# Reordering the sixteen closing products of a modulated attention and expert block, and splitting one reciprocal in four

## What was changed

The eight sums were started one after the other, each with its b2 product and then its x2 / gb product. Now the eight x2 / gb products come first, each starting its bank, and the eight b2 products follow. The waits for a bank to be free move to the x2 / gb product with the start of the sum; the third sum's also waits for the copy of the transposed gates, since its bank held them. The reciprocal of gb, one VectorE instruction over all four batches after the relu of tile 16, becomes four of one batch each, after the relus of tiles 16 to 19. The product x2 * (1 / gb) of batch b stays after the relu of tile 17 + b.

```diff
--- before.py
+++ after.py
@@ -747,23 +747,25 @@
                     mm = nc.tensor.transpose(BT[1][0:TPB * E, b * P:(b + 1) * P], dense[b][:].rearrange("p t e -> p (t e)"), ident[:])
                 mm.then_inc(S["gT_psum"], 1)
 
-            def start_sum(c):
+            def add_base(c):
+
+                b, half = parts[c]
+                pe.wait_ge(S["base_ok"], b + 1)
+                if c == 2:
+                    pe.wait_ge(S["gT_ok"], 1)
+                if c == 3:
+                    pe.wait_ge(S["xtT_ok"], TILES)
+                if c >= 6:
+                    pe.wait_ge(S["y_ok"], TILES - 1 + (c - 6))
+                product(SUM[c], ident[:], x2[:, b, half].rearrange("p t d -> p (t d)"), last=False)
+
+            def add_b2(c):
 
                 b, half = parts[c]
                 if c == 0:
                     pe.wait_ge(S["gT_ok"], 1)
                     pe.wait_ge(b2_in, 16 * TPB)
-                if c == 3:
-                    pe.wait_ge(S["xtT_ok"], TILES)
-                if c >= 6:
-                    pe.wait_ge(S["y_ok"], TILES - 1 + (c - 6))
-                product(SUM[c], denseT[:, b], b2_blocks[:, half].rearrange("g t d -> g (t d)"), last=False)
-
-            def add_base(c):
-
-                b, half = parts[c]
-                pe.wait_ge(S["base_ok"], b + 1)
-                product(SUM[c], ident[:], x2[:, b, half].rearrange("p t d -> p (t d)"), first=False, last=False)
+                product(SUM[c], denseT[:, b], b2_blocks[:, half].rearrange("g t d -> g (t d)"), first=False, last=False)
 
             def sum_picks(c):
 
@@ -878,8 +880,9 @@
                     gates_transposed()
             second(TILES - 1)
             for c in range(len(parts)):
-                start_sum(c)
                 add_base(c)
+            for c in range(len(parts)):
+                add_b2(c)
             for c in range(len(parts)):
                 sum_picks(c)
 
@@ -1219,12 +1222,12 @@
 
                     dve.wait_ge(S["gT_psum"], 1)
                     nc.vector.tensor_copy(denseT[:].rearrange("g b p -> g (b p)"), BT[1][0:TPB * E, :]).then_inc(S["gT_ok"], 1)
-                if j == 16:
-                    nc.vector.reciprocal(inv_gb[:], modB[:, :, GB]).then_inc(S["inv_ok"], 1)
+                if 16 <= j < 16 + B:
+                    b = j - 16
+                    nc.vector.reciprocal(inv_gb[:, b], modB[:, b, GB]).then_inc(S["inv_ok"], 1)
                 if 17 <= j < 17 + B:
                     b = j - 17
-                    if b == 0:
-                        dve.wait_ge(S["inv_ok"], 1)
+                    dve.wait_ge(S["inv_ok"], b + 1)
                     nc.vector.tensor_tensor(x2[:, b], x2[:, b], inv_gb[:, b:b + 1].broadcast_to([P, TPB, P]),
                                             ALU.mult).then_inc(S["base_ok"], 1)
```

## What the kernel has to compute

```python
x = L0_attn_x                                   # (4, 512, 128)
mod = (_silu(L0_c) @ L0_wmod).reshape(L0_c.shape[0], 6, 1, -1)
sa, ca, ga, sb, cb, gb = (mod[:, i] for i in range(6))
ga = (2 * (ga >= 0) - 1) * jnp.maximum(jnp.abs(ga), 0.25)
gb = (2 * (gb >= 0) - 1) * jnp.maximum(jnp.abs(gb), 0.25)
h = _layernorm(x) * (1 + ca) + sa
x = x + ga * attention(h)
h = _layernorm(x) * (1 + cb) + sb
# experts: gate = softmax(h @ gate_w + gate_b), the 2 best of 8;
#   expert_out[e] = relu(h @ w1[e] + b1[e]) @ w2[e] + b2[e]     (w1: 128x512, w2: 512x128)
#   ffn = sum over the 2 picks of gate * expert_out
x = x + gb * ffn(h)
```

## Baseline

| what | value |
|---|---|
| median of 3 runs | 169.75 us (168.44 to 170.85) |
| the profiled execution's own time | 169.9 us |
| its span in the profile | 168.1 us |
| TensorE matmul busy | 150.3 us, 89% |
| VectorE busy | 110.1 us, 66% |
| ScalarE busy | 86.3 us, 51% |
| GpSimd busy | 87.6 us, 52% |
| chain that ended last | TensorE 80%, VectorE 7%, issue 4%, ScalarE 3%, DMA 3% |

### One profiled run, no edit

One profiled execution on the slowest core, in us unless ns is written; L12 is line 12 of the kernel. 1 busy time (PEld: TensorE's weight loads), 2 busy tenths in 40 slices (PEclk: granted clock), 3 DMA queues, 4 the chain that ended last, 5 costly groups with the idle time before them and its releaser, 6 DMA issues.

```text
span 168.1 us, 4259 instructions
## 1 busy us (share of the span) xinstructions
PE 150.3 (89%) x1192; PEld 136.3 (81%) x1192; DVE 110.1 (66%) x522; ACT 86.3 (51%) x236; POOL 87.6 (52%) x119
## 2 busy tenths in 40 slices
PE   7499798899886956999999999699999999999993
PEld 2267687788775854999999999699999999978893
DVE  6478579687789889935646758997556655610172
ACT  1112672869775462697887555456556566310000
POOL 6212256410877878777777777535545554560000
PEclk9858999999999555599999999999999999999999
DMA  4910789700111115026442533311211000004944
GB/s 106 279 26 2 217 318 395 264 21 4 34 50 48 48 53 126 32 63 158 124 141 67 156 110 98 94 46 52 69 60 35 31 35 26 33 12 123 357 143 125
DMA packets 20271, 17.57 MB, mean 105 GB/s; under 512 B 3779, under 2 KB 16650, under 8 KB 20250
## 3 DMA queue, kind: packets, MB, share of 16 engines
q1 hardware_dynamic: 15786, 11.64, 23.5%
q0 software_dynamic: 2272, 4.24, 7.1%
q10 hardware_dynamic: 2192, 1.45, 2.7%
HBM read 11.42 MB, written 6.34 MB: 106 GB/s over the span
## 4 chain that ended last, share of the span: by engine, by line
PE 80%; DVE 7%; issue 4%; ACT 3%; DMA 3%; SPq 1%; DVEq 0%
PE BQ L723 21%; PE BV L738 11%; PE BM L738 10%; PE BQ L583 7%; PE BS L682 3%; PE BT L714 3%; DMA xc<-in_L_attn_Wo 3%; PE BS L810 3%; PE BV L583 2%; PE BT L702 2%; PE BT L583 2%; PE BS L583 2%; PE BV L648 1%; PE BT L594 1%; PE BT L695 1%
## 5 line engine op out<-in xcount | busy, mean ns | idle before, releaser
L1107 DVE TENSOR_SCALAR relu<-BQ,b_cols 128x128 f32<-128x128 f32 x132 | 37.1, 343 | 25.7 <-PE BQ L723 25.4
L403 POOL DMA_INDIRECT y_dram<-y,xt x39 | 38.4, 985 | 26.4 <-ACT y L483 15.7
L723 PE MATMUL BQ<-xtT,w_now 128*128 128x128 f32 x312 | 43.2, 283 | 0.2 <-issue 0.2
L381 POOL DMA_INDIRECT rows_dram<-rows,slot x32 | 31.7, 991 | 16.6 <-issue 7.9
L723 PEld LDWEIGHTS BQ<-xtT,w_now 128*128 128x128 f32 x312 | 39.7, 199 | 0.4 <-issue 0.4
L463 ACT ACTIVATE w_now<-w_sb 128x512 f32 x39 | 24.6, 631 | 7.3 <-issue 7.3
L738 PE MATMUL BV<-w_sb,relu 128*128 x160 | 21.7, 279 | 0.2
L738 PE MATMUL BM<-w_sb,relu 128*128 x152 | 20.2, 276 | 1.3 <-DVE relu L1107 1.3
L738 PEld LDWEIGHTS BV<-w_sb,relu 128*128 128x128 f32 x160 | 19.5, 192 | 1.1 <-issue 0.6
L467 ACT ACTIVATE xtT<-BT 128x128 f32<-128x128 f32 x39 | 11.1, 284 | 17.0 <-PE BT L714 17.0
L738 PEld LDWEIGHTS BM<-w_sb,relu 128*128 128x128 f32 x152 | 18.5, 192 | 1.5 <-issue 1.5
(11 more groups left out here) (227 smaller groups left out, 257.9 us busy)
## 6 DMA issues: line engine op xcount, KB each, us to landing
xt<-rows_dram SPq DMA_DIRECT2D x39, 65.0 KB, 1.9
w_sb<-in_L_ffn_w SPq DMA_DIRECT2D x1, 2048.0 KB, 10.1
x_all<-in_L_attn_x SPq DMA_DIRECT2D x4, 256.0 KB, 5.2
w_sb<-y_dram SPq DMA_DIRECT2D x4, 256.0 KB, 5.2
w_sb<-y_dram ACTq DMA_DIRECT2D x4, 256.0 KB, 5.5
out_x<-x_all SPq DMA_DIRECT2D x8, 128.0 KB, 1.8
modB<-mod_dram SPq DMA_DIRECT2D x3, 256.0 KB, 3.7
y_dram<-y,xt POOLq DMA_INDIRECT x39, 2.3
```

The costliest lines, as they stand in the source:

```text
L381: nc.gpsimd.indirect_dma_start(rows_dram, bass.IndirectOffsetOnAxis(slot[b][:, t, k:k + 1], 0), rows[b][:, k, t], None).then_inc(rows_out[ ...
L403: nc.gpsimd.indirect_dma_start(y_dram, bass.IndirectOffsetOnAxis(xt[i][:, DEST:DEST + 1].bitcast(U32), 0), y[i][:], None, bounds_check=N * ...
L723: mm = nc.tensor.matmul(FG[u][:, k * P:(k + 1) * P], w1_now[u][:, k * P:(k + 1) * P], xtT[u][:], start=True, stop=True)
L1107: ins = nc.vector.tensor_scalar(relu[u][:, k], FG[u][:, k * P:(k + 1) * P], b1_e[:, k:k + 1], 0.0, ALU.add, ALU.max)
```

## On the chip

Faster: a run takes 1.5% less time than it did.

| | before | after |
|---|---|---|
| median of 22 executions | 170.24 us (168.44 to 175.59) | 168.91 us (166.01 to 170.62) |
| ratio | | 0.9846, 95% interval 0.9808 to 0.9885 |
| span of the profiled execution | 168.1 us | 167.3 us |
| first closing product to the last product (chain) | 148.78 to 165.39, 16.6 us | 147.70 to 164.56, 16.9 us |

The kernel became faster, by 1.2 to 1.9%, which is 2.6 us of 170.24 (2.0 to 3.3). The ratio leaves out the executions over 1.5% slower than the fastest of their own kernel, 5 of 22 before and 13 of 22 after, the changed kernel's profiled one among them; over all executions the medians are only 1.3 us apart. The changed kernel's profile is 0.8 us shorter than the one before. In it TensorE's clock fell to the lower level near the end, so the parts have to be read apart.

A forecast was written before the change was run, and what follows sets the result against it. TensorE was taken to bound the kernel where the change acts. The closing products' 0 us and the reciprocal's -1.5 + 1.4 = -0.1 us gave 169.6 us, with a range of 168.2 to 171.0 us.

The forecast's parts named there:

- The change only reorders these sixteen products, so 0 us.: Closing products, 148.78 to 159.00 us: the same 64 matmuls at 0.16 us, 10.2 us in any order, so 0 us.
- The products are what the end waits for.: Closing products: from 148.78 to 159.00 us the chain of waits is nothing but these 16 products, 10.2 us.
- The reciprocal's stall is spread, not removed: -0.1 us.: Reciprocal on VectorE, tiles 16 to 20: quarters make TensorE 1.4 us late instead of 1.5, so -0.1 us.
- The other side: Whole reciprocal before the change: its 3.34 us on VectorE makes TensorE start tile 17's second-layer product 1.5 us late.

## Looking back

### Why the prediction was wrong: what separates two matmuls isn't in their count

No change was forecast, -0.1 us and 169.6 us, and the kernel became 1.5% faster. Its median of 168.91 us lay within the range of 168.2 to 171.0, but not by the reasons given.

**The main cause: 32-row and 128-row products no longer alternate.** The b2 products multiply over 32 rows (8 experts of 4 row blocks), those with the identity over 128. Each step from one kind to the other costs TensorE 0.19 us. Six kernels that differ in the number of such steps show it, all at full clock there. Each length goes from the end of the last tile's product, which is over 128 rows, to the end of the last closing product; so a step into the closing products counts, and one out of them doesn't.

| closing products | steps | us |
|---|---|---|
| alternating, all over 128 rows | 0 | 7.15 |
| all x2 / gb first, all over 128 rows | 0 | 7.15 |
| all x2 / gb first, then all b2 | 1 | 7.34 |
| all b2 first, then all x2 / gb | 2 | 7.54 |
| the kinds in the order b2, x2, x2, b2, b2, x2, ... | 9 | 8.87 |
| alternating, as before | 16 | 10.22 |

(10.22 - 7.15) / 16 = 0.192 us, (8.87 - 7.15) / 9 = 0.191 and (7.54 - 7.15) / 2 = 0.195. The change takes the steps from 16 to two, one among the closing products and one into the picks behind them, and the closing products from 10.22 to 7.34 us. The old order with every product over 128 rows keeps the order, the banks and the operands' turns, and loses the whole 3.07 us, so it is the row count and nothing else of the order. The kernels' times agree: the ratio was 0.9846 with the whole change, 0.985 (0.973 to 0.997) with the reorder alone, and 0.9843 (0.971 to 0.998) with the old order and every product over 128 rows. The Trainium skill says in "TensorEngine Tiling (Array Packing)", section Key Properties, that "Changing tiling mode (not just tile) drains the TensorE", and its section Available Configurations lists tiles of 32 rows apart from those of 128. The traces agree in that a change costs, 0.19 us each; that it is a drain they don't show.

**"The change only reorders these sixteen products, so 0 us."** This step failed, and it carries the error. It took the 0.160 us of a record of a closing product (2.56 us for 16) as the price of work, two records to a matmul, and then argued that the same matmuls cost the same in any order. But the next line of the same chain of waits had the picks with y, 128 x 128 in float32 as well, at 0.89 us for 8: 0.111 us. Two rates for matmuls of equal width, with TensorE never idle by its records, was the sign that part of the 0.160 was no matmul. The busy share hides it: the records stretch over the gap (0.71 us for a product that starts 0.64 after the last, against 0.61 and 0.445). The weight loads don't hide it. Of the kernel before, by stretch (window, length, PE, PEld, ...):

```profile
148.80:158.90 10.10, 10.10 (x65) 8.29 (x66) 0.43 (x1) 0.37 (x1) 1.85 (x2) 1.00 0.54 171
```

TensorE is busy for 10.10 us of 10.10 and its weight loads for 8.29, where with every product over 128 rows they fill 2.00 of every 2.00 us.

**"The products are what the end waits for."** Right: the chain of waits ran through all of them, so what they lost came off the path, at full clock. It is nearly used up, though. In the old order with every product over 128 rows, TensorE waited 0.52 us among the picks for VectorE's sum, which had waited for a load of y; with the reorder alone it waited 0.18 us for such a load.

**"The reciprocal's stall is spread, not removed: -0.1 us."** (One instruction of 3.34 us became four, each in another tile's time.) The mechanism was right and the size off: about -1 us, 1.06 lost against 2.0. TensorE was indeed late at tiles 19 and 20 and not at 17 and 18. But the term came from durations, 1.13 + 0.84 + 0.68 = 2.65 us for a relu, a quarter and a product on VectorE. Instructions of VectorE overlap at their ends: a quarter has 0.94 us in its record but the next instruction starts 0.86 after it (105.83 to 106.69), the product's successor 0.54 after (106.69 to 107.23), and relu to reciprocal is 1.03 (107.23 to 108.26). That is 2.43 us, a lag of 0.53 a tile instead of 0.75. TensorE lost 1.06 us to it, by tile 22, not 1.4. The other side was sized too small as well: with the whole reciprocal TensorE was 2.0 us late once the product of tile 18 started, not the 1.5 that its first late product showed. With the split alone, tile 16 to the last tile took 41.72 us instead of 42.76, yet the ratio was 0.9986 (0.9934 to 1.0039): a real second cause in the trace, too small for the kernel's time to confirm.

**Why it isn't more.** The end, from the first closing product to TensorE's last, took 16.61 us before. With the change and every product over 128 rows it took 13.88, all at full clock: the closing products gave 3.07 and the picks behind them took 0.34 more. With 0.8 us for the split that is 3.5; that kernel's ratio of 0.9772 is 3.9 us, with an interval of 2.2 to 5.6. The change as it is has two steps left, one among the closing products and one into the picks, 0.38 us. So it is worth about 3.1 us at full clock, an estimate from these rows, and the ratio's 2.6 us (2.0 to 3.3) agrees.

The medians of all executions are only 1.3 us apart. In the changed kernel's profiled execution (169.11 us) the clock was at its lower level from 153.9 to 160.75 us, and the end took 16.86 us instead of some 14.3. How many executions have that is not shown, as only one was traced; but over its 22 executions the changed kernel's mean granted clock was 0.918, and 0.930 over 27 of the kernel before.

Why the clock falls is open. By its records TensorE was busy in every microsecond from 150 us on when it fell. The Trainium skill says in "TensorE: Matmul & The Clock Gate", Part 1, that the clock follows how busy the engine has been recently; this trace doesn't show that cause. It fell late with only the split too (alternating order, from about 157 us on) and with only the reorder; it did not in the profiled execution of the kernel before, with b2 first or with nine steps, nor in either one with 128 rows only. So it comes in both orders. That 32-row products favour a fall fits this and is not shown.

### What to carry to other kernels

Group matmuls by the number of rows they contract over, or give them all the same number with zero rows, where a small one stands among full ones: a step between kinds cost 0.19 us here, nearly as much as one float32 matmul of 128 columns (0.22). Divide a group's time by its count and compare with groups of the same width elsewhere in the trace; an engine can be 100% busy by its records and still run at 70% of its rate (7.15 of 10.22 us here). For an engine that has to keep up with another, add up distances from start to start, not durations, and look two tiles on for what a late product costs.

### What the runs showed of the hardware

- A change between matmuls over 32 and over 128 rows costs TensorE 0.19 us, in either direction (eight records took 1.08 us after a step to 32 rows, 1.09 after one to 128, 0.89 without a step); a product over 32 rows takes as long as one over 128 (0.445 us for two matmuls of 128 columns in float32).
- Zero rows up to 128 cost TensorE nothing in the closing products and took 3.1 us off them in the old order (10.22 to 7.15 us).
- The granted clock fell from 1.00 to 0.50 for 6.8 us, from 153.9 us on, while TensorE was recorded as busy without a gap from 150 us to 161.
- A VectorE reciprocal of 128 x 128 took 0.94 us by its record, 0.86 from start to start; one of 128 x 512 took 3.34 us.
